# Chunk attention rebuilt around a table of x, with the layer norm's last step on ScalarE

### What does this kernel compute?

```python
attn = jnp.einsum('bhcqd,bhckd->bhcqk', q, k) * SCALE
attn = jax.nn.softmax(jnp.where(mask, jnp.float32(-65000.0), attn), axis=-1)
out_local = jnp.einsum('bhcqk,bhckd->bhcqd', attn, v)
cum_k = jnp.cumsum(k.mean(axis=3), axis=2)      # shifted by one chunk: zeros first
cum_v = jnp.cumsum(v.mean(axis=3), axis=2)      # the same
cross = jax.nn.sigmoid(jnp.einsum('bhcsd,bhcd->bhcs', q, cum_k) * SCALE)
out = out_local + cross[..., None] * cum_v[:, :, :, None, :] * 0.5
# heads put together, then out @ W_out, the residual x and a layer norm (mean, variance, no gain)
```

### What was edited?

`combine` now multiplies each stored tile of x with a constant 0/1 table and so gets, for each of the 64 chunks, the sum of x over all chunks before it; this table goes to DRAM. Chunk attention loads it, projects it once to `cum_k` and `cum_v`, and writes `cum_v` to DRAM; each tile then loads its two rows of `cum_v`, broadcast to 64 partitions each, where running sums stood. The spread k covers four heads per half of the rows in place of eight, and the scores are eight matmuls of 64 rows and 256 columns in place of four of 128 rows and 512 columns. v is projected once per tile, not twice, and ScalarE copies it straight into the pairs; two columns of ones beside each pair make TensorE produce the sums of the probabilities. The next tile's scores are issued before this tile's values, and output, residual and norm of a tile come two tiles later. The norm's last step is a ScalarE activation with a scale and a shift that GpSimd works out in three steps.

```diff
-        kx = s.sbuf("kx", [P, KT, CH, HH, CHUNK])
+        kx = s.sbuf("kx", [P, KT, CH, HALF, CHUNK])
-        v = [s.sbuf(f"v{u}", [P, CH, DIM]) for u in (0, 1)]
-        v_pairs = [s.sbuf(f"v_pairs{u}", [P, CH, HH, 2, C_DIM]) for u in (0, 1)]
+        v_pairs = [s.sbuf(f"v_pairs{u}", [P, CH, HH, PAIR]) for u in (0, 1)]   # PAIR = 2 * C_DIM + 2
...
 # sync
+                def load_before(t, u):
+                    wait(sp, crossed, t - 2)
+                    for ch in range(CH):
+                        sp.dma_start(before_v[u][ch * CHUNK:(ch + 1) * CHUNK, :],
+                                     cum_v_dram[bass.ds(t * CH + ch, 1), :].to_broadcast([CHUNK, DIM]))\
+                            .then_inc(before_loaded[u], DMA)
...
+                sp.wait_ge(cum_v_sb, 1)
+                sp.dma_start(cum_v_dram, cum_v[:, :]).then_inc(cum_v_stored, DMA)
+                sp.wait_ge(cum_v_stored, DMA)
+                def tile(t, u, i, more):
+                    if not beyond(t + 2):
+                        wait(sp, xT_ps, t)
+                        load(t + 2, u)
+                    load_before(t, u)
+                    load_res(t, u)             # waits for res_done of t - 2
+                    if not before(t, 2):
+                        store(t - 2, u)        # waits for y_done of t - 2
 # gpsimd: running_k and running_v are gone
+                def before_k(t, u):
+                    wait(pool, z_ps, t - 2)
+                    pool.tensor_tensor(k_mean[u][:, :, :, :], cum_k[:, :, bass.ds(t * CH, CH)]..., head_mask..., ALU.mult)
+                def row_factor(t, u):
+                    wait(pool, eps_done, t)
...
+                    pool.tensor_tensor(rstd[u][:, :], var_eps[:, :], minus_half[:, :], ALU.pow).then_inc(rstd_done.sem, 1)
+                    wait(pool, rstd_done, t)
+                    pool.tensor_tensor(mean_rstd[:, :], mean_var[:, 0:1], rstd[u][:, :], ALU.mult).then_inc(scaled_mean.sem, 1)
+                    wait(pool, scaled_mean, t)
+                    pool.tensor_tensor(shift[u][:, :], mean_rstd[:, :], minus_one[:, :], ALU.mult).then_inc(shift_done.sem, 1)
                 def tile(t, u, i, more):
+                    if more:
+                        before_k(t + 1, 1 - u)
+                    if not before(t, 2):
+                        row_factor(t - 2, u)
 # scalar: turned_x is one copy, not three
                 def keep_v(t, u):
                     wait(act, v_ps, t)
-                    act.copy(v[u][:, :, :], ps_v[:, :, :]).then_inc(v_sb.sem, 1)
+                    wait(act, pv_ps, t - 2)
...
+                    for ch in range(CH):
+                        for j in (0, 1):
+                            rows = slice(j * CHUNK, (j + 1) * CHUNK)
+                            mm = act.copy(v_pairs[u][rows, ch, :, j * C_DIM:(j + 1) * C_DIM],
+                                          ps_v[ch * CHUNK:(ch + 1) * CHUNK, :]
+                                          .rearrange("p (n j d) -> p n j d", j=2, d=C_DIM)[:, :, j, :])
+                def normalise(t, u, pair):
+                    wait(act, shift_done, t)
+                    act.wait_ge(y_stored[u], (pair + 1) * DMA)
+                    act.activation(y[u][:, :], res[u][:, :], ACT.Identity, bias=shift[u][:, :], scale=rstd[u][:, :])\
+                        .then_inc(y_done.sem, 1)
                 def tile(t, u, i, more):
+                    if not before(t, 2):
+                        turned_o(t - 2)
+                    keep_v(t, u)
                     if more:
                         keep_q(t + 1)
+                    score_exp(t)
+                    if not beyond(t + 2):
+                        turned_x(t + 2, u)
                     turned_probs(t, 0)
                     turned_probs(t, 1)
+                    if more:
+                        gate_exp(t + 1, 1 - u)
+                    if not before(t, 2):
+                        normalise(t - 2, u, i - 1)
 # vector: sum_probs, the sum over keys and normalise are gone
                 def statistics(t, u, pair):
                     wait(dve, y_ps, t)
+                    if not beyond(t + 3):
+                        wait(dve, v_ps, t + 3)
...
+                def factors(t, u):
+                    wait(dve, pv_ps, t)
+                    wait(dve, cross_exp, t if beyond(t + 1) else t + 1)
+                    dve.reciprocal(inv_total[:, :].rearrange("p (n j) -> p n j", j=2), by_pair[:, :, 2 * C_DIM:PAIR])
...
                 def tile(t, u, i, more):
                     mask_and_shift(t)
                     if more:
                         spread_k(t + 1)
+                    if not before(t, 1):
+                        factors(t - 1, 1 - u)
+                        outputs(t - 1, 1 - u, i + u - 1)      # o_local, and o_cross from before_v
+                    if not before(t, 2):
+                        statistics(t - 2, u, i - 1)
+                    if not before(t, 1):
+                        both_parts(t - 1)
 # tensor
                 def project_v(t, u):
+                    wait(pe, xT_sb, t)
                     wait(pe, v_sb, t - 1)
+                    if not before(t, 4):
+                        wait(pe, res_done, t - 4)
+                    for k in range(KT):
+                        mm = pe.matmul(ps_v, xT[u][:, k, :], w_qkv[:, k, 2 * DIM:3 * DIM], ...)
                 def score(t):
+                    for n, j in ((0, 0), (0, 1), (1, 0), (1, 1)):
+                        rows = slice(j * CHUNK, (j + 1) * CHUNK)
+                        for ch in range(CH):
+                            q = slice(ch * CHUNK, (ch + 1) * CHUNK)
+                            mm = pe.matmul(ps_s[q, j, n * HALF:(n + 1) * HALF, :].rearrange("p h k -> p (h k)"), qT[rows, n, q],
+                                           kx[rows, n, ch, :, :].rearrange("p h k -> p (h k)"), start=True, stop=True)
                 def tile(t, u, i, more):
+                    if not before(t, 2):
+                        turn_o(t - 2)
                     if more:
+                        project(t + 1, 1 - u)
+                    if not before(t, 2):
+                        project_out(t - 2)
+                    if not beyond(t + 2):
+                        turn_x(t + 2, u, i + 1)
                     if more:
+                        project_v(t + 1, 1 - u)
                     turn_probs(t, 0, more)
                     turn_probs(t, 1, more)
+                    if more:
+                        score(t + 1)
+                    values(t, u)
+                    if more:
+                        gate_args(t + 1, 1 - u)
 # combine
+            @block.tensor
+            def _(pe):
+                pe.wait_ge(after_in, DMA)
+                for t in range(TILES):
+                    pe.wait_ge(y_done, t + 1)
+                    start = CHUNKS - 2 - CH * t
+                    mm = pe.matmul(ps_prefix[:, 0:DIM], after[:, start:start + CHUNKS], x_all[:, t, :],
+                                   start=(t == 0), stop=(t == TILES - 1))
+                mm.then_inc(prefix_ps, 1)
...
+                dve.wait_ge(prefix_ps, 1)
+                dve.tensor_copy(prefix[:, :], ps_prefix[:, 0:DIM]).then_inc(prefix_sb, 1)
...
+                sp.wait_ge(prefix_sb, 1)
+                sp.dma_start(prefix_dram, prefix[:, :]).then_inc(prefix_stored, DMA)
```

More of the change, by code:

```diff
@@ L972, in chunk_attention @@
         causal = s.sbuf("causal", [P, CHUNK])
[L973 to L976, removed]
+        head_mask = s.sbuf("head_mask", [P, HALF + HH])
+        prefix = s.sbuf("prefix", [CHUNKS, DIM])
+        prefix_T = s.sbuf("prefix_T", [P, KT, CHUNKS])
+        cum_k = s.sbuf("cum_k", [P, KT, CHUNKS])
+        cum_v = s.sbuf("cum_v", [CHUNKS, DIM])
+        before_v = [s.sbuf(f"before_v{u}", [P, DIM]) for u in (0, 1)]
         minus_half = s.sbuf("minus_half", [P, 1])
@@ L1003, in chunk_attention @@
         oT = s.sbuf("oT", [P, KT, P])
-        res = s.sbuf("res", [P, DIM])
+        res = [s.sbuf(f"res{u}", [P, DIM]) for u in (0, 1)]
         stats = s.sbuf("stats", [P, 6])
@@ L1007, in chunk_attention @@
         var_eps = s.sbuf("var_eps", [P, 1])
-        rstd = s.sbuf("rstd", [P, 1])
+        rstd = [s.sbuf(f"rstd{u}", [P, 1]) for u in (0, 1)]
+        mean_rstd = s.sbuf("mean_rstd", [P, 1])
+        minus_one = s.sbuf("minus_one", [P, 1])
+        shift = [s.sbuf(f"shift{u}", [P, 1]) for u in (0, 1)]
         spare = s.sbuf("spare", [P, 2])
@@ L1034, in chunk_attention, with before, beyond @@
         eps_done, rstd_done, y_done = c("eps_done"), c("rstd_done"), c("y_done")
+        scaled_mean, shift_done = c("scaled_mean"), c("shift_done")
+        def before(t, n):
+            return isinstance(t, int) and t < n
+        def beyond(t):
+            return isinstance(t, int) and t >= TILES
         with nc.Block() as block:
@@ L1043, in load_res @@
                 def load_res(t, u):
+                    wait(sp, res_done, t - 2)
```

(175 more changed lines are left out.)

201 lines of the change are left out of this document (90 added, 111 removed).

### Where does the old version spend its time?

How to read it: one execution, slowest core, us unless ns; L and a number is a source line. 1 busy time by engine, 2 the same in 40 slices (tenths; PEclk the granted TensorE clock), 3 DMA queues, 4 the chain that set the end, 5 groups by cost and what they waited for, 6 DMA issues and landing times. The chain is left out here.

```text
span 3178.4 us, 60888 instructions
## 1 busy us (share of the span) xinstructions
PE 2724.4 (86%) x20008; PEld 1964.7 (62%) x20009; DVE 1694.6 (53%) x4449; ACT 1127.2 (35%) x2610; POOL 670.1 (21%) x682
## 2 busy tenths in 40 slices
PE   4877776899999829999799999969989999996998
PEld 1446666899999716666455555545645555553655
DVE  4765455111111169999677777733327777773343
ACT  1650031222222233333265555521116555552111
POOL 0000030222222103333222222210112222221211
PEclk9989985899999969999799999989999999998999
DMA  2117633455555451111211111111121111111121
GB/s 57 33 53 231 205 107 116 163 181 181 181 181 181 149 180 36 32 33 35 66 51 54 54 54 54 50 63 50 42 71 44 54 54 53 53 53 56 49 68 37
DMA packets 232306, 275.37 MB, mean 87 GB/s; under 512 B 20842, under 2 KB 206467, under 8 KB 232070
## 3 DMA queue, kind: packets, MB, share of 16 engines
q1 hardware_dynamic: 208380, 236.13, 23.5%
q10 hardware_dynamic: 16906, 18.88, 2.0%
q0 software_dynamic: 6912, 18.88, 1.9%
HBM read 233.29 MB, written 40.54 MB: 86 GB/s over the span
## 5 line engine op out<-in xcount | busy, mean ns | idle before, releaser
L272 POOL TENSOR_TENSOR win_inv_norm<-win_norm,win_minus_half 128x8 f32<-128x8 f32 x128 | 236.0, 1862 | 727.7 <-DVE win_norm L395 727.7
L310 ACT ACTIVATE win_probs<-win_masked,win_bias,win_inv_norm 128x256 f32<-128x256 f32 x512 | 303.0, 595 | 90.7 <-DVE win_bias L424 90.7
L2384 PEld LDWEIGHTS expert_ps_h<-expert_xT,first_high 128*128 128x128 f32 x2304 | 270.4, 193 | 5.5 <-issue 1.9
L2384 PE MATMUL expert_ps_h<-expert_xT,first_high 128*128 128x128 f32 x2304 | 271.0, 276 | 1.3 <-DVE expert_xT L2348 0.7
L2403 PE MATMUL expert_ps_y<-first_low,expert_hT 128*128 x1152 | 260.4, 379 | 0.0
L418 DVE CUSTOM_DVE_ANT_0 win_masked<-win_ps_s,win_mask 128x256 f32<-128x256 f32 x512 | 196.4, 421 | 119.8 <-issue 96.9
L495 PE MATMUL win_ps_qk<-last_w_qkv,win_hT 128*128 128x512 f32 x512 | 253.9, 620 | 1.4 <-issue 1.4
L2403 PEld LDWEIGHTS expert_ps_y<-first_low,expert_hT 128*128 128x128 f32 x1152 | 213.3, 190 | 26.1
L2336 ACT ACTIVATE expert_hT<-expert_ps_h 128x512 f32<-128x512 f32 x144 | 86.1, 598 | 282.9 <-PE expert_ps_h L2384 282.9
L950 PE MATMUL ffn_ps_y<-last_w_down,ffn_hidden 128*128 128x256 f32 x768 | 174.4, 381 | 5.5 <-DVE ffn_hidden L885 5.5
L940 PE MATMUL ffn_ps_a<-ffn_hT,last_w_up 128*128 128x512 f32 (+1 forms) x384 | 177.8, 592 | 0.0
(11 more groups left out here) (266 smaller groups left out, 5182.5 us busy)
## 6 DMA issues: line engine op xcount, KB each, us to landing
first_high<-expert_up SPq DMA_DIRECT2D x72, 1024.0 KB, 5.0
first_low<-taps_by_start SPq DMA_DIRECT2D x32, 576.0 KB, 5.0
first_low<-taps_by_start ACTq DMA_DIRECT2D x32, 576.0 KB, 4.8
win_inv_wide<-inv_rows SPq DMA_DIRECT2D x128, 128.0 KB, 3.0
first_low<-expert_down SPq DMA_DIRECT2D x8, 1024.0 KB
first_low<-out_rows SPq DMA_DIRECT2D x16, 512.0 KB, 8.7
win_rot<-rotary SPq DMA_DIRECT2D x64, 128.0 KB, 2.2
inner<-win_y SPq DMA_DIRECT2D x64, 128.0 KB, 1.7
```

The costliest lines, as they stand in the source:

```text
L272: pool.tensor_tensor(inv_norm[u][:, a, :], norm2[:, a, :], minus_half[:, :], ALU.pow)\
L310: act.activation(probs[:, p % 2, j, :], masked[:, p % 2, j, :], ACT.Exp, bias=bias[:, p, j:j + 1], scale=inv_norm[u][:, 0, h:h + 1], accum ...
L2384: mm = pe.matmul(ps_h[:, u, n, f * P:(f + 1) * P], w_up[u][:, k, cols], xT[u][:, k, :], start=(k == 0), stop=(k == KT - 1))
```

### What were the times without the change?

| what | before |
|---|---|
| time, median of 3 runs (lowest, highest) | 3183.85 us (3181.62, 3185.7) |
| the profiled execution: its own time, its span | 3180.22 us, 3178.4 us |
| busy over the span: TensorE, VectorE, ScalarE, GpSimd | 86%, 53%, 35%, 21% |
| 1,180 to 1,540 us (360 us): TensorE, VectorE, ScalarE, GpSimd busy | 324.63, 347.63, 131.97, 128.86 us |
| the same stretch: granted TensorE clock, share of it | 1.00 |
| 1,165 to 1,180 us: granted TensorE clock | 0.69 |
| `chunk_o` (L1294), mean in the steady tiles; in the last tile | 1.395 us; 0.42 us |
| last instruction of `combine` on ScalarE ends; first load of chunk attention | 1155.9 us; 1160.23 us |
| last store of chunk attention; first load of window attention | 1557.38 us; 1560.30 us |

### Did it help?

New time over old: 0.967, so faster.

The changed kernel takes 3079.65 us (median of 4 runs, 3075.29 to 3085.53) against 3184.77 us (median of 4, 3181.62 to 3189.83): 0.967 of the time, 95% interval 0.9648 to 0.9692, 105 us less. The two profiled executions, 3180.22 and 3082.12 us, lie 98.1 us apart, and so do their spans; that difference divides as follows (us, from the timelines).

A forecast was written before the change was run, and what follows sets the result against it. VectorE was taken to end each chunk-attention tile, TensorE close behind; both fall near 7.5 us, 8.2 per tile with waits. 31 x 3.4 = 105 us gained, against 14 us of extra work: 3,092 us, range 3,065 to 3,122.

The forecast's parts named there:

- VectorE would lose 4.0 us per tile: Chunk attention: sums 1.22 and 0.41, spreads of k 1.08, norm step 0.33, last addition about 0.95 leave VectorE, needing 7.6.
- The spread of k: VectorE, chunk attention: two spreads shrink from 1,024 to 512 elements, about 0.68 us each, taking 1.08 us per tile away.
- The last addition was stretched by GpSimd, worth 0.95 us: VectorE, chunk attention: takes 1.40 us while GpSimd works on v, 0.42 with GpSimd idle; about 0.95 us more goes.
- TensorE would go from 10.5 to about 7.3 us: Chunk attention, busy per tile: running v's matmuls (1.3 us) and half of v's projection (0.95) go, scores shrink.
- The scores: TensorE, chunk attention: half the columns and four array quarters instead of two halves, from 1.94 to about 1 us.
- Both engines near 7.5, and 8.2 us per tile with waits: Chunk attention: VectorE and TensorE near 7.5 us, either may wait for the other; 8.2 per tile gains 105 us.
- The way to a slower kernel: Chunk attention: new waits in order, statistics through store to next load, make a tile 12 us, about 3,210; chance 0.025.
- 14 us for the prefix, the start and the deeper drain: Combine's end and chunk attention's ends: prefix matmul, store, projection, cum_v write, two constants, deeper drain; 14 us together, estimated.
- The norm's last step: Chunk attention: the normalising step, 0.33 us per tile, goes from VectorE to ScalarE.

### Why was the prediction right?

The main cause: the change took nearly 4 us of work per tile from VectorE and 3 us from TensorE at the same time, and the two together end the tile. VectorE's busy time fell from 11.22 to 7.39 us per tile, TensorE's from 10.48 to 7.52, and the tile from 11.62 to 8.19; over 31 tiles that is 106.5 us. Neither cut carries the gain alone. With 2.65 of VectorE's 3.83 us put back into the changed kernel, as instructions whose results nobody uses, a tile took 10.40 us; with six unused matmuls, which brought TensorE back to 10.53 us of work, 11.15. Of the gain of 3.43 us per tile that leaves 1.22 and 0.47.

By TensorE's account the gain also holds waits: 0.55 us per tile for VectorE's last addition and 0.57 for ScalarE's copies are gone, and 0.63 for the load of x are new. The new order of a tile's work was not tested by itself. Before, VectorE was busy for 11.22 of 11.62 us, so with VectorE's work as it was the order could have gained 0.40 us per tile at most.

Point by point:

- *VectorE would lose 4.0 us per tile.* Its busy time fell by 3.83. The spread of k measured 0.69 us (0.68 forecast). The forecast took the 4.0 from the tile of 11.62 us and so had VectorE need 7.6; taken from VectorE's own 11.22 it is 7.2, and 7.39 was measured.
- *The last addition was stretched by GpSimd, worth 0.95 us.* It fell from 1.40 to 0.43 us. In the kernel before with GpSimd's work on v cut to two elements an instruction, which leaves v out of the outputs, it fell to 0.46, so the cause is shown; yet the tile went only from 11.62 to 11.05 us, for there TensorE stood next, with 10.45 us of work and 0.57 of waits for ScalarE's copies. The Trainium skill ("SBUF — State Buffer", SBUF: two separate sides) says that a VectorE instruction with two SBUF inputs and a GpSimd instruction that reads SBUF exclude each other for a whole instruction on a shared port pair. The trace of the kernel before agrees in the main: GpSimd's spreading of v ran from 1503.68 to 1504.95 us, and the addition, begun at 1503.83, ended only at 1505.23. But these last 0.28 us are less than the 0.42 that the addition takes alone, so by these spans it was not shut out for the whole of GpSimd's instruction.
- *TensorE would go from 10.5 to about 7.3 us.* It went to 7.52. The scores fell from 1.94 to 1.1 us, forecast about 1. The Trainium skill ("TensorEngine Tiling (Array Packing)", Available Configurations) lists 64 x 64 as four tiles against two of 128 x 64. By that and with half the columns the time would halve, to 0.97 us from the 1.94 measured, an estimate; the 1.1 measured come close to it. With the scores alone back at four matmuls of 128 rows and 512 columns, and k spread over eight heads for them, the changed kernel's tile took 8.96 us in place of 8.19, which is 24 us over the tiles.
- *Both engines near 7.5, and 8.2 us per tile with waits.* 8.19 was measured. The 0.7 us above the engines' work had no sum behind them, and the forecast looked for them in transposes and copies, so that 8.2 met 8.19 is luck. After the change TensorE's matmuls wait for no copy. The load of x, a tile's input, stood behind the store of y, a finished tile, in SyncE's order, and TensorE waited 0.63 us per tile for it. With that load issued one tile earlier a tile took 7.59 us and the kernel 3063.95 us.
- *The way to a slower kernel*, the new order of waits from the statistics to the next load of x, was real: that ring set the tile, but at 8.19 us and not at the 12 that a slower kernel needed.
- *14 us for the prefix, the start and the deeper drain.* This is the mis-sized term: in the two profiled executions it cost 3.6 us (1.9 + 2.9 - 1.2). The end of `combine` grew by 1.9 us: the prefix matmuls (to 1160.28 us) and the store of the prefix (issued at 1160.76) run partly beside the last stores of x, issued up to 1158.42 us, whose landing the stage waits for in any case (before, the next load came 3.9 us after the last of them was issued). The start grew by 2.9 us; and the drain, though one tile deeper, was 1.2 us shorter (why was not tested). The difference, 10 us, is most of the 12 by which the forecast of 3092 us lies above the measured 3079.65.
- *The norm's last step* was a small part: moved alone in the kernel before, it gave 0.9985 of the time (0.9975 to 0.9995), about 5 us.

### What carries over to other kernels?

Where a second engine is busy for nine tenths of what the first is, price a cut on both: what is taken from the first alone is worth at most the distance to the second, with the second's own waits. Here 0.97 us taken from VectorE gave 0.57, about what TensorE had waited for VectorE (0.55). After the cut look for the ring that the new order closes; here a load whose buffer was long free waited in a queue behind a store that was among the last things of a tile to be ready, and issuing it one tile earlier was worth 15.7 us. Extra work at the ends of such a change can be cheap where it runs beside transfers that the stage waits for in any case: here all of it cost 3.6 us, not the 14 forecast.

### What did the runs show of the hardware?

An addition of 128 x 256 numbers from SBUF, 0.42 us alone, took 1.40 us beside one instruction of GpSimd that reads SBUF (the spreading of v, 1.27 us), while VectorE's addition from PSUM beside GpSimd's next two took 1.21 us as elsewhere. VectorE's loss to GpSimd, 0.97 us per tile, thus lay in one instruction, in the tile read here begun 0.15 us after GpSimd's. The activation that forms y took 595 ns for 128 x 256 elements with scale and shift read from SBUF, where ScalarE's copies of the same size from PSUM took 355 to 373.
